# A state-space tower on one core: u*dt on POOL, the projections of a step spread over its slots, out_proj and the gates in the middle of the next step

## What was changed

- The product u*dt (`take_dtu`) goes from VectorE to POOL, behind the slots 19, 20 and 21.
- TensorE's in_proj goes from slots 0, 1, 3, 5, 6, 8 to 0, 2, 4, 5, 6, 8, with one z block before the last u block; x_proj and turn_b come one slot later; the three transposes of u*dt come in slots 21 to 23. The PSUM banks are dealt out anew.
- out_proj of a step goes from slots 7 and 10 of the next step to 14 and 18, with its residual adds; all three gates on POOL run in slots 2, 4 and 6 of the next step; the D products come later too.
- D is loaded with A instead of with the weights of out_proj, and kept for two steps.
- In the mixture, a group of four blocks is summed two blocks later.

The core of the diff:

```diff
--- before
+++ after
@@ -261,17 +263,18 @@
 
 
         U_BANKS = (f_bank, k_bank, c_bank)
-        Z_BANKS = (k_bank, f_bank, k_bank)
-        XP_BANK = f_bank
-        BT_BANK = k_bank
-        DT_BANKS = (f_bank, k_bank, f_bank)
+        Z_BANKS = (f_bank, k_bank, f_bank)
+        U_USE, Z_USE = (1, 2, 4), (3, 5, 6)
+        XP_BANK = k_bank
+        BT_BANK = f_bank
+        DT_BANKS = (c_bank, k_bank, f_bank)
         NORM_BANK = k_bank
-        TURN_BANKS = (f_bank, k_bank, f_bank)
-        BACK_BANKS = (c_bank, c_bank, f_bank)
+        TURN_BANKS = (k_bank, f_bank, k_bank)
+        BACK_BANKS = (f_bank, c_bank, c_bank)
         OUT_BANK = c_bank
+        IN_ORDER = (0, 1, 3, 2, 4, 5)
         XP, DT = 2 * IB, 2 * IB + 1
         FUSES = DT + IB
-        KUSES = IB + KT
         N_CONST = 7
 
         def seq_inner(v):
...
@@ -548,27 +551,41 @@
                     pool.wait_ge(ln1_ready, fi.count(1, 1))
                 pool.tensor_tensor(w_t[:, m, :], w_t[:, m, :], exp_t[:, m, :], ALU.subtract).then_inc(q_ready, 1)
 
+            def take_dtu(fi, m):
+
+                pool.wait_ge(ndt_ready, fi.count(IB, m + 1))
+                for a in range(SEQP):
+                    t = slice(2 * S * a, 2 * S * (a + 1))
+
+                    def seqs(v):
+                        return v.rearrange("p (b h t) -> p b h t", b=2, h=2)
+
+                    ins = pool.tensor_tensor(exp_t[:, m, t].rearrange("p (h b t) -> p b h t", h=2, b=2),
+                                             seqs(u_buf[:, fi.parity, m, t]), seqs(ndt[:, m, t]), ALU.mult)
+                ins.then_inc(dtu_ready, 1)
+
             def step(g, first=False, front=True, norm=True):
-                f, h = g.plus(1), g.plus(2)
+                f, h, b = g.plus(1), g.plus(2), g.plus(-1)
                 for j in range(SLOTS):
                     times_c(g, j)
-                    if j == 6 and not first:
-                        gate_z(g.plus(-1), 2)
-                    if j == 14:
-                        gate_z(g, 0)
-                    if j == 22:
-                        gate_z(g, 1)
+                    if j in (2, 4, 6) and not first:
+                        gate_z(b, j // 2 - 1)
                     if front and j in (16, 17, 18):
                         add_ln(f, j - 16)
-                    if norm and j == 20:
+                    if front and j in (19, 20, 21):
+                        take_dtu(f, j - 19)
+                    if norm and j == 22:
                         scale_x(h)
 
             scale_x(Step(0, 0))
             for m in range(IB):
                 add_ln(Step(0, 0), m)
+            for m in range(IB):
+                take_dtu(Step(0, 0), m)
             scale_x(Step(0, 1))
             steps_loop(pool, step)
-            gate_z(Step(0, steps - 1), 2)
+            for i in range(IB):
+                gate_z(Step(0, steps - 1), i)
 
         @block.scalar
         def _(act):
...
@@ -719,32 +737,34 @@
                 for j in range(SLOTS):
                     if j == 20 and front:
                         take_a(f)
+                    if j in (10, 18):
+                        keep_y(g, (j - 10) // 8)
+                    if j == 2 and not first:
+                        keep_y(g.plus(-1), 2)
                     if j + 4 < SLOTS:
                         decays(g, j + 4)
                     elif front:
                         decays(f, j + 4 - SLOTS)
-                    if j == 2 and not first:
-                        keep_y(g.plus(-1), 2)
-                    if j in (10, 18):
-                        keep_y(g, (j - 10) // 8)
                     if j == 0:
-                        spread_diag(g, PER_IB - 1)
+                        keep_dtu(g, 2)
+                    if j < 4:
+                        spread_diag(g, 4 + j)
                     if front:
-                        if j in (1, 2, 4):
-                            conv_first(f, j // 2)
-                        if j in (4, 5, 7):
-                            tanh_u(f, (4, 5, 7).index(j))
-                        if j in (6, 7, 9):
-                            tanh_z(f, (6, 7, 9).index(j))
-                    if norm and j == 10:
+                        if j in (1, 3, 6):
+                            conv_first(f, j // 2 if j < 6 else 2)
+                        if j in (4, 6, 8):
+                            tanh_u(f, j // 2 - 2)
+                        if j in (5, 7, 9):
+                            tanh_z(f, (j - 5) // 2)
+                    if norm and j == 9:
                         square(h)
                     if front:
-                        if j == 10:
+                        if j == 11:
                             take_x_proj(f)
+                        if j in (12, 13, 14):
+                            abs_relu(f, j - 12)
                         if j == 12:
                             take_bt(f)
-                        if j in (12, 13, 14):
-                            abs_relu(f, j - 12)
                         if j == 14:
                             soft_exp(f)
                     if norm and j == 16:
...
@@ -935,18 +955,6 @@
                 dve.scalar_tensor_tensor(out=ndt[:, m, :], in0=rel_t[:, m, :], scalar=-1.0, in1=w_t[:, m, :],
                                          op0=ALU.mult, op1=ALU.subtract).then_inc(ndt_ready, 1)
 
-            def take_dtu(fi, m):
-                dve.wait_ge(ndt_ready, fi.count(IB, m + 1))
-                for a in range(SEQP):
-                    t = slice(2 * S * a, 2 * S * (a + 1))
-
-                    def seqs(v):
-                        return v.rearrange("p (b h t) -> p b h t", b=2, h=2)
-
-                    ins = dve.tensor_tensor(exp_t[:, m, t].rearrange("p (h b t) -> p b h t", h=2, b=2),
-                                            seqs(u_buf[:, fi.parity, m, t]), seqs(ndt[:, m, t]), ALU.mult)
-                ins.then_inc(dtu_ready, 1)
-
             def scan(g, j):
                 dve.wait_ge(b_full_lo, g.count(SLOTS, j + 1))
                 dve.wait_ge(b_full_hi, g.count(SLOTS, j + 1))
@@ -961,14 +969,15 @@
 
             def gate_d(g, i):
 
-                dve.wait_ge(k_full, g.count(KUSES, i + 1))
+                dve.wait_ge(k_full, g.count(IB, i + 1))
                 if i == 0:
-                    dve.wait_ge(wb_in, g.layers(16))
-                dve.scalar_tensor_tensor(out=gated[:, i, :], in0=u_buf[:, g.parity, i, :], scalar=d_v[:, i:i + 1],
+                    dve.wait_ge(d_ready, g.count(1, 1))
+                dve.scalar_tensor_tensor(out=gated[:, i, :], in0=u_buf[:, g.parity, i, :],
+                                         scalar=d_v[:, g.parity, i:i + 1],
                                          in1=BACK_BANKS[i][:, :], op0=ALU.mult, op1=ALU.add).then_inc(g_ready, 1)
 
             def residual(g, k):
-                dve.wait_ge(k_full, g.count(KUSES, IB + 1 + k))
+                dve.wait_ge(out_full, g.count(KT, 1 + k))
                 x = x_all[:, k, g.tokens()]
                 dve.scalar_tensor_tensor(out=x, in0=OUT_BANK[0:KP, :], scalar=0.25, in1=x,
                                          op0=ALU.mult, op1=ALU.add).then_inc(x_ready, 1)
@@ -983,43 +992,40 @@
                             tap(f, 0, 2)
                         if j == 3:
                             tap(f, 0, 3)
-                            tap(f, 1, 1)
                     if j == 4 and not first:
                         gate_d(b, 2)
                     if front:
                         if j == 4:
+                            tap(f, 1, 1)
+                        if j == 5:
+                            silu_u(f, 0)
                             tap(f, 1, 2)
                             tap(f, 1, 3)
-                        if j == 5:
+                        if j == 6:
+                            silu_z(f, 0)
+                        if j == 7:
+                            silu_u(f, 1)
                             tap(f, 2, 1)
                             tap(f, 2, 2)
-                        if j == 6:
+                        if j == 8:
+                            silu_z(f, 1)
                             tap(f, 2, 3)
-                            silu_u(f, 0)
-                        if j == 7:
-                            silu_u(f, 1)
-                            silu_z(f, 0)
-                        if j == 8:
+                        if j == 9:
                             silu_u(f, 2)
-                            silu_z(f, 1)
-                    if j == 9 and not first:
-                        residual(b, 0)
-                    if front and j == 10:
-                        silu_z(f, 2)
-                    if j == 12 and not first:
-                        residual(b, 1)
-                    if j == 13:
-                        gate_d(g, 0)
-                    if front:
+                        if j == 10:
+                            silu_z(f, 2)
                         if j == 15:
                             less(f)
-                        if j in (18, 19):
```

(146 more changed lines are left out.)

## The computation

```python
def mamba_layer(x, p):                      # 16 layers, I = 384 channels, N = 16 states, R = 48
    h = rmsnorm(x, nw)
    u, z = jnp.split(jnp.einsum('blh,ch->blc', h, in_w), 2, axis=-1)
    u = jax.nn.silu(causal_conv(u, cw, cb))             # 4 taps
    proj = jnp.einsum('bli,ci->blc', u, xp_w)
    dt_r, Bm, Cm = proj[..., :R], proj[..., R:R + N], proj[..., R + N:]
    dt = jax.nn.softplus(jnp.einsum('blr,ir->bli', dt_r, dtw) + dtb)
    A = -jnp.exp(a_log)
    # scan over time: s = exp(dt*A) * s + (dt*u) * B ; y = sum_n s*C
    y = selective_scan(u, dt, A, Bm, Cm, dp)            # + u * D
    y = y * jax.nn.silu(z)
    return x + jnp.einsum('bli,hi->blh', y, ow)

h = h + tower(layernorm(h))
# mixture: 8 subspaces, top 4 of 64 experts of 32 hidden units each, then a small gelu layer
h = h + mixture(layernorm(h))
```

## The kernel as it stood

| | |
|---|---|
| time, median of 3 | 14225.81 us (14188.36 to 14226.82) |
| the profiled execution | 14218.92 us, span 14217.1 us |
| busy: TensorE matmul | 11518.9 us (81%) |
| busy: VectorE | 12087.1 us (85%) |
| busy: ScalarE | 9809.9 us (69%) |
| busy: POOL | 9100.4 us (64%) |
| mean granted TensorE clock | 0.914 |

### Profiler output for the unedited kernel

How to read it: one execution, slowest core, us unless ns; L and a number is a source line. 1 busy time by engine, 2 the same in 40 slices (tenths; PEclk the granted TensorE clock), 3 DMA queues, 4 the chain that set the end, 5 groups by cost and what they waited for, 6 DMA issues and landing times. The chain is left out here.

```text
span 14217.1 us, 204065 instructions
## 1 busy us (share of the span) xinstructions
PE 11518.9 (81%) x64240; PEld 7105.3 (50%) x64240; DVE 12087.1 (85%) x9303; ACT 9809.9 (69%) x20387; POOL 9100.4 (64%) x4045
## 2 busy tenths in 40 slices
PE   4888888888888888888888888888888888856566
PEld 2555555555555555555555555555555555522122
DVE  6888888898888888889888888988888888856666
ACT  5777777777777777777777777777677777645555
POOL 5777777777777777777777777777777777700000
PEclk7999999999999999999999999999999999978788
DMA  2111111111111111111111111111111111100000
GB/s 55 49 49 41 49 50 44 45 51 45 43 50 49 44 44 52 44 45 49 51 42 47 49 47 42 49 52 41 47 49 45 44 51 45 41 19 12 13 10 13
DMA packets 591745, 606.31 MB, mean 43 GB/s; under 512 B 47729, under 2 KB 580898, under 8 KB 590242
## 3 DMA queue, kind: packets, MB, share of 16 engines
q1 hardware_dynamic: 587554, 585.62, 12.8%
q0 software_dynamic: 3072, 6.30, 0.2%
HBM read 568.73 MB, written 10.49 MB: 41 GB/s over the span
## 5 line engine op out<-in xcount | busy, mean ns | idle before, releaser
L535 POOL TENSOR_TENSOR state<-state,c_bc 128x1024 f32<-128x1024 f32 x3072 | 7647.4, 2491 | 3230.5 <-DVE state L957 3221.8
L957 DVE TENSOR_TENSOR_SCAN state<-decay,b_bank 128x1024 f32<-128x1024 f32 x3072 | 6956.3, 2276 | 1304.1 <-PE b_bank L1271 1205.6
L688 ACT ACTIVATE decay<-dt_w,ea 128x508 f32<-128x508 f32 x6144 | 4018.6, 708 | 1435.8 <-DVE state L957 1359.9
L1271 PE MATMUL b_bank<-d_b,dtu_t 64*128 64x256 f32 x24576 | 3779.0, 429 | 850.7 <-DVE state L957 806.9
L1284 PE MATMUL y_bank<-ident,state 128*128 128x128 f32 x24576 | 3455.6, 286 | 519.3 <-ACT y_rows L715 514.6
L1284 PEld LDWEIGHTS y_bank<-ident,state 128*128 128x128 f32 x24576 | 2933.0, 147 | 1608.2 <-issue 963.3
L1271 PEld LDWEIGHTS b_bank<-d_b,dtu_t 64*128 64x128 f32 x24576 | 2284.5, 201 | 1628.0 <-DVE state L957 1002.7
L701 ACT ACTIVATE d_b<-id,bt 128x64 f32<-128x64 f32 x8192 | 2052.5, 334 | 0.0
L946 DVE TENSOR_TENSOR exp_t<-u_buf,dt_w 128x256 f32<-128x256 f32 x768 | 1477.5, 1962 | 13.3
L1317 PE MATMUL c_bank<-gated,wbk 128*96 128x512 f32 x1536 | 747.3, 624 | 235.9 <-POOL gated L542 235.0
L1216 PE MATMUL k_bank<-xn_rs,win 96*128 96x512 f32 x1536 | 764.1, 620 | 2.9 <-DVE u_buf L908 2.6
(11 more groups left out here) (219 smaller groups left out, 11571.3 us busy)
## 6 DMA issues: line engine op xcount, KB each, us to landing
c_bc<-c_scratch SPq DMA_DIRECT2D x1024, 512.0 KB, 3.7
win<-in_w_in_dram SPq DMA_DIRECT2D x16, 576.8 KB, 4.2
c_scratch<-bct SPq DMA_DIRECT2D x512, 8.0 KB, 1.5
wbk<-in_w_back_dram SPq DMA_DIRECT2D x16, 289.5 KB, 2.8
xn_rs<-dt_w SPq DMA_DIRECT2D x32, 128.0 KB, 2.3
xn_rs<-state SPq DMA_DIRECT2D x32, 128.0 KB, 2.3
xn_rs<-win SPq DMA_DIRECT2D x32, 128.0 KB, 2.3
h_scratch<-c_bc SPq DMA_DIRECT2D x4, 768.0 KB, 3.4
```

What stands on the lines that cost most here:

```text
L535: pool.tensor_tensor(s_j, s_j, c_bc[:, QN * q:QN * q + QN, 2 * S * pr:2 * S * (pr + 1)].rearrange("p n (b t) -> p b n t", b=2), ALU.mult). ...
L688: act.activation(decay[:, grp % 3, :, n, 1:S], nd[:, :, 1:S], ACT.Exp, scale=ea[:, a:a + 1]).then_inc(decay_full, 1)
L957: dve.tensor_tensor_scan(state[:, j % RS, :, :, :].rearrange("p a n t -> p (a n t)"), decay[:, j // 2 % 3, 2 * pr:2 * pr + 2, :, :].rearra ...
L1271: ins = pe.matmul(out_v, dtu_t[rows, i, 2 * pr + h, :], d_b[rows, pr, h, QN * q:QN * q + QN, :], start=True, stop=True)
```

## Measured

The kernel now needs 9.9% less time.

The changed kernel took 12812.6 us (median of 4, 12795.3 to 12818.9) against 14213.7 us before (median of 4; the table ahead has three of them): ratio 0.9014, 95% interval 0.8997 to 0.9031, 1401 us less. That is faster than the fast end of the range, and nearly twice the 740 us that were forecast.

A forecast was written before the change was run, and what follows sets the result against it. The prediction held that no engine is full and a different one binds each slot in turn; u*dt's 6.8 us, out_proj's 0 to 2 us and 2 us given back net about 5.8 us, times 128 steps 740 us: 13480 us, between 13150 and 13850.

The forecast's parts named there:

- the fast end of the range: Whole kernel: the lowest time the prediction allowed, 13150 us.
- the 740 us that were forecast: Tower: a net saving of about 5.8 us of each 94 us step, times 128 steps.
- the mechanism for u*dt: Last slots of a step: VectorE is the bound there, and moving u*dt to POOL takes 11.6 us a step off it.
- moving 5.6 us of out_proj to the middle evens TensorE: Early and middle slots: out_proj's move evens TensorE's load but fills light slots, counted as 0 to 2 us gained.
- The step on u*dt: Slots with u*dt: VectorE loses 11.6 us a step, four slots save 6.8 us, the step's end gives back 2 us.
- 4.8 forecast: Per step: the net in us forecast for u*dt's move, from 6.8 us saved and 2 us given back.
- the 3.7 us that were forecast: Slots with u*dt: what POOL needs per slot after the move, 2.49 + 1.25 us, instead of 5.4 us.
- four times 5.4 us: Slots with u*dt before the change: four slots taken at 5.4 us each, the base of the 6.8 us saving.
- the three slots that were read: Last slots before the change: from the scan at 6025.75 to the one at 6041.95, 16.2 us, 5.4 us each.
- POOL's price: u*dt on POOL: three products of 512 columns at 1.25 us each, 3.7 us a step.
- the chain of u*dt, transpose and drive: Step's end: the longer chain of scan, POOL, transpose and drive was to give back 2 us a step.
- The mixture, perhaps 10 us: Mixture: the later batch hides one wait per four blocks, perhaps 10 us.

## Afterwards

### Why the prediction came out too slow

The direction was right (faster), and so was the mechanism for u*dt. The size was not: 740 us were forecast, 1401 us measured.

**The main cause of the outcome** is two gains of about equal size. VectorE's u*dt held up the scans at the end of each step: with that product alone put back on VectorE, the changed kernel took 13608.6 us, 796 us more. The other gain is the rearrangement of all the rest: in that same run, with no help from the moved product, the time was 615 us under the kernel before, of which 48 us lie in the mixture (1761.7 to 1713.5 us behind the last residual add). With u*dt alone moved to POOL, the kernel before took 13613.1 us, 610 us less. The two gains taken singly make 1225 us; the other 180 us or so appear only when both are there, most of it in the three slots at a step's boundary, to which the rearrangement adds 1.3 us without the moved product (10.64 to 11.96 us) and 0.1 us beside it (15.10 to 15.23 us).

**The step that failed: "moving 5.6 us of out_proj to the middle evens TensorE, but fills slots that were light: I count 0 to 2 us".** This term was mis-sized. Without the moved product the rearrangement took 4.3 us off the step (95.84 to 91.51 us), and beside it 6.0 us (91.20 to 85.21 us). 4.1 us of it lie in slots 2 to 17, which took 58.55 us before and 54.41 us in every version with the whole new order of projections and out_proj, wherever u*dt ran. Two things were overlooked. First, only out_proj was counted, though in_proj, the gates, the transposes and ScalarE's order moved too; with out_proj alone put back in slots 9 and 10 the changed kernel took 13069.3 us, so its place is worth 257 us, 2.1 us a step. In slots 2 to 17 it took back only 1.4 us (55.81 us); the other 2.7 us there come from moves that the sum did not have. Second, a busy TensorE does not weigh the same in all slots: two early slots with out_proj's 5.6 us of work took 9.68 us against 5.68 us without it, while three slots of the middle grew by 2.6 us from taking it in. Which of the other moves carries the rest (about 490 us: 800 less 257 and less the mixture's 48) was not separated. The one that was tried, ScalarE's order of its spreads of the diagonal, added to the kernel before with u*dt on POOL, gave no gain: slot 23 lost 3.3 us and slot 1 took 3.4 us, and the kernel went from 13613.1 to 13781.7 us.

**The step on u*dt: VectorE loses 11.6 us a step, so slots 18 to 21 save 6.8 us, of which 2 us are given back.** In kind this held, and with the kernel before as the base the net was nearly exact: u*dt moved alone gave 4.65 us a step against 4.8 forecast. But this is luck, since both parts were too small and their errors cancel. Slots 18 to 21 fell by 9.2 us. After the move they took 15.23 us, 3.8 us each, near the 3.7 us that were forecast; it is the base that was low. They took 24.45 us before, not four times 5.4 us: the three slots that were read, 16.2 us, are the slots 19 to 21, and slot 18, which also holds a u*dt, took 8.25 us. At the step's boundary three slots went from 10.64 to 15.10 us, 4.5 us given back instead of 2. POOL's price was low too: a block takes two pieces of 0.80 us, so 1.6 us and not 1.25, or 4.8 us a step instead of 3.7. In the changed kernel the product's move was worth more, 6.3 us a step (91.51 to 85.21), with 3.3 us given back; there slots 18 to 21 took 12.75 us, 3.2 us each, which is less than POOL's work in them. POOL may lag behind the scans by some slots, for there are four state buffers, and it did: in slot 23 its product began 6.0 us behind the scan's end on average, 1.4 us before the change.

How the lag is paid at a boundary, in a stretch of the changed kernel's timeline:

```profile
6081.91 1.42 POOL L563 TENSOR_TENSOR exp_t<-u_buf,dt_w 128x256 f32<-128x256 f32 x2
...
6083.28 2.37 POOL L538 TENSOR_TENSOR state<-state,c_bc 128x1024 f32<-128x1024 f32 x1
...
6085.60 2.36 POOL L529 TENSOR_TENSOR xn_rs<-xn_rs 96x1024 f32<-96x1024 f32 x1
6086.11 2.29 DVE L965 TENSOR_TENSOR_SCAN state<-decay,b_bank 128x1024 f32<-128x1024 f32 x1 [0.82 <-PE b_bank L1275]
...
6088.02 1.98 PE L1220 MATMUL f_bank<-xn_rs,win 96*128 96x512 f32 x4 [2.04 <-POOL xn_rs L529]
6089.84 1.04 PE L1288 MATMUL y_bank<-ident,state 128*128 128x128 f32 x8
...
6090.81 1.13 PE L1275 MATMUL b_bank<-d_b,dtu_t 64*128 64x256 f32 x8
...
6092.24 2.29 DVE L965 TENSOR_TENSOR_SCAN state<-decay,b_bank 128x1024 f32<-128x1024 f32 x1 [3.84 <-PE b_bank L1275]
```

POOL goes without a gap from the last u*dt through a product with C to the scaling of x for the next front. The first in_proj waits 2.04 us for it, and since TensorE keeps its order, the drive of the next slot stands behind in_proj and the transposes; the scan idles 3.84 us. This is one of two kinds of boundary that take turns: the wait for the scaled x stands at every second one. TensorE's waits in 9 ms of the tower (us in total, times, longest), in the changed kernel and then with u*dt alone moved:

```profile
PE k_bank L1259 <- POOL exp_t L563: 147.0, 210, 0.7
PE f_bank L1259 <- POOL exp_t L563: 115.9, 105, 1.1
PE f_bank L1220 <- POOL xn_rs L529: 108.0, 53, 2.1
PE b_bank L1275 <- ACT d_b L719: 77.8, 29, 3.0
```

```profile
PE b_bank L1275 <- ACT dtu_t L725: 301.7, 99, 3.2
```

The prediction looked for the bill in the chain of u*dt, transpose and drive. With u*dt alone moved it is there: in every step the drive waits 3.0 us for ScalarE's copy of the transposed u*dt. With ScalarE's spreads in the new order besides, that wait is gone, but the first in_proj's wait for the scaled x grew from 28 to 162 us. In the changed kernel the bill is spread: the transposes wait 263 us for u*dt, the first in_proj 108 us for POOL's next task, and the drive at the other boundaries mostly for ScalarE's spread of the diagonal or for nothing that the profile shows. With a minimum on VectorE in the product's place, one operand from PSUM, so that POOL is free of u*dt, the three boundary slots took 10.81 us.

**What was not asked: why six small products cost VectorE 11.6 us.** The prediction took their 1.97 us each as given. The shortest in the kernel before took 0.41 us; the rest is waiting inside the operation for POOL, as two things show. With u*dt on VectorE, a pair of pieces ended 0.3 and 0.6 us behind POOL's running operations in the slots looked at. With the second operand taken from PSUM instead of SBUF (u*dt left out, the minimum of u and a bank's content in its place) all pieces took 0.41 to 0.42 us, and the kernel 12590.6 us, 1018 us less than with both operands in SBUF on the same engine. The Trainium skill, page "SBUF — State Buffer", section "Who interferes with whom", says that a VectorE instruction with two SBUF inputs contends with a GpSimd instruction that reads SBUF, and that with at most one SBUF input, outside the two-port modes, it does not; this case's runs agree (1.61 us against 0.42 us). VectorE's other operations of that kind became cheaper in the changed kernel as well, by which work of POOL they met: the one over 1536 columns, which makes the small term of the softplus, took 2.60 us before, where it started 0.30 us behind one of POOL's gates in the step looked at, and 1.73 us after. It took 2.60 us also with u*dt alone moved, so this comes with the other moves; its slot did not get shorter by it (4.73 us before, 4.85 us after).

**TensorE's clock** was not in the sum. Over the middle of the tower the granted clock was 0.93 of full speed before and 0.97 after (mostly the level of 2.4 GHz, with short stretches at 1.2 GHz), and the mean drive matmul of the whole run went from 429 to 409 ns. Of the whole run, 2445 us lay at 1.2 GHz before and 1424 us after. Before, behind a pause of 5.60 us, eight drive matmuls took 2.08 us, where they take 1.13 us at 2.4 GHz; such pauses are fewer now, since TensorE's drive waited 588 us for the scans in 9 ms of the tower before and 128 us after. That the clock gave a part of the gains above is likely, but no run separates it.

**The mixture, perhaps 10 us**: it was 48 us. Its order of sums is all that the change alters there.

### What to carry to other kernels

In a pipeline of slots, fill a table of slot lengths from the trace before costing a move: work taken from slots where its engine is the bound counts for most of its length (here 4.0 us for 5.6 us of work), and what it costs in slots with another bound must be read there, not set equal. Read every slot that the work touches: the one left out here was the longest. Compare an operation's mean with its shortest instance; the factor of five here was waiting inside for another engine, and one operand from PSUM gives back the wait, and moving the operation frees its engine of the wait and the work, less what the other engine then has to pay. When work goes to an engine that may lag, look for the bill where its buffers run out or where the next stage waits for it, here in three slots at the step's boundary. And test two moves both singly and together: 180 us here belong to neither alone.

### What the runs showed of the hardware

A third way beat both placements of u*dt in the time, though that run does not compute u*dt: the operation with one operand from PSUM took 0.42 us on VectorE against 0.80 us on POOL, and the kernel was 222 us faster than the changed one. A kernel that gives the right u*dt would first have to bring one operand into a free bank of PSUM, and no run shows what that costs. The blocking goes both ways: POOL's two pieces took 1.41 us in two slots of a step that were looked at, and 1.89 us in the third, where VectorE's operation that makes -dt (two SBUF inputs, 0.66 us, started 0.04 us ahead) was running.
